# Half 0's first units of a state-space scan: dt of chunk 0 alone, B of units 0 and 1 from TensorE, rows of B and C in memory by pairs of chunks

### What is the reference?

```python
h = layernorm(x) * (1 + ca) + sa            # x: 512 x 128 per core
xc, z = h @ in_proj_w.T + in_proj_b         # two halves of 128
xs = silu(conv1d(xc, 4 taps))
B, C = xs @ B_w.T + B_b, xs @ C_w.T + C_b   # 512 x 32
dt = clip(softplus(xs @ dt_w.T + dt_b), 0.001, 0.2)
# for each t, 128 channels x 32 states:
state = clip(state * exp(dt * A) + dt * B * xs, -10, 10);  y = sum_n C * state
y = y * silu(z);  x = x + ga * layernorm(y @ out_w.T + out_b + h)
# then a layer of 16 experts, 2 chosen per row, and a shared one; x = x + gb * that
```

### What was edited?

- TensorE makes dt of chunk 0 (64 columns) first, then B and C, then dt of the other 192 columns; exp, ln and the sums follow in the same two parts.
- B of units 0 and 1 is spread over the partitions by TensorE from the rows of B in SBUF, and VectorE multiplies it by U.
- In memory B and C stand by pairs of chunks (two blocks of 128 steps). Of group 0 only B's second pair is loaded, and C comes in two transfers.
- Half 1's convolution is spread over the prologue. Its silu is taken out of it: GpSimd cuts the values at -80 (`xs`, unit 2), ScalarE takes exp(-x), GpSimd adds 1 (`xd`, unit 3), VectorE takes the reciprocal and GpSimd multiplies (`xr`, unit 4). B, C and dt of half 1 are made in unit 5 (`steps`), their store is in unit 6.
- The product of unit 0 stands behind the scan of unit 2. The modulation matmuls go from the prologue to unit 8, and clip, sums, centre and ratios of half 1 to units 8 to 11.

```diff
         if u < HALF:
-            out += [("d", u), ("seed", u)]
+            out += [("ub", 1)] * (u == 1) + [("d", u), ("seed", u)]
...
         if u == 1:
             out += [("ub", 2), ("ub", 3)]
-        elif u != 2 and u + 1 < NU:
+        elif u not in (0, 2) and u + 1 < NU:
             out += [("ub", u + 1)]
+        if u > 2:
+            out += [("prod", u - 1)]
         if u > 1:
-            out += [("prod", 0 if u == 2 else u - 1), ("wc", u)]
+            out += [("wc", u)]
...
         out += [("scan", u)]
         if u == 2:
-            out += [("prod", 1)]
+            out += [("prod", 0), ("prod", 1)]
...
-    items = [("exp", 0), ("ub", 0), ("steps", 1), ("exp", 1), ("ratios", 0)]
+    items = [("exp", 0), ("ub", 0), ("exp", 1), ("ratios", 0), ("inv", (0, 0))]
     w = EARLY_W
     for u in range(HALF):
-        beside = {0: [("inv", (0, j)) for j in range(SIZES[0])] + [("inv", (1, j)) for j in range(AHEAD)], 4: [("store_rows", 1), ("load_bias", 0)], 6: [("soft", 1)],
-                  7: [("clip", 1)], 8: [("mods", 0), ("sums", 1)], 9: [("guards", 0), ("centre", 1)], 10: [("bias", 0), ("ratios", 1)], 11: [("u", 1)], 12: [("brows", 0)],
+        beside = {0: [("inv", (0, j)) for j in range(1, SIZES[0])] + [("inv", (1, j)) for j in range(AHEAD)], 2: [("xs", 1)], 3: [("xd", 1)],
+                  4: [("load_bias", 0), ("xr", 1)], 5: [("steps", 1)], 6: [("store_rows", 1)], 7: [("soft", 1)],
+                  8: [("clip", 1), ("mods", 0)], 9: [("guards", 0), ("sums", 1)], 10: [("bias", 0), ("centre", 1)], 11: [("ratios", 1), ("u", 1)], 12: [("brows", 0)],
...
-        DT_PS = [EB[1][:, 0:TB], YSA[:, 0:TB]]
-        BC_PS = [EB[1][:, 512:512 + TB], YSA[:, TB:2 * TB]]
-        B0_PS = F[1][:, 0:SIZES[0] * CHUNK]
+        DT0_PS = F[0][:, 0:CHUNK]
+        DT_PS = [EB[1][:, 0:TB], F[0][:, 0:TB]]
+        BC_PS = [EB[1][:, 512:512 + TB], F[0][:, TB:2 * TB]]
+        B_PS = [F[1][:, 0:SIZES[0] * CHUNK], F[2][:, 0:SIZES[0] * CHUNK]]
...
-        BCD = nc.dram_tensor("bc_rows", (NB * 2 * N, TB), F32).ap()
+        BCD = nc.dram_tensor("bc_rows", (NB * PAIRS * 2 * N, PW), F32).ap()
...
+            pair = t[:, 0:n * TB].rearrange("p (h n t) -> p h n t", h=PAIRS, t=PW)[:, k // 2, :, :]
+            return pair[:, :, k % 2 * CHUNK:(k % 2 + 1) * CHUNK]
+
+        def inverse(t, n, k):
+
...
-            def rows(step, row0, tile):
+            def pairs(b):
+                return BCD[b * PAIRS * 2 * N:(b + 1) * PAIRS * 2 * N, :].rearrange("(h r) t -> h r t", h=PAIRS)
+
+            def rows(step, row0, tile, parts=slice(0, PAIRS)):
                 b, g = divmod(step, NG)
                 n0, n = FIRST[g], SIZES[g]
-                r0 = b * 2 * N + row0 + n0
-                src = BCD[r0:r0 + n, :].rearrange("n t -> (n t)")
-                return sp.dma_start(tile[:, 0:n * TB], src.unsqueeze(0).broadcast_to([P, n * TB]))
+                src = pairs(b)[parts, row0 + n0:row0 + n0 + n, :].rearrange("h n t -> h (n t)")
+                dst = tile[:, 0:n * TB].rearrange("p (h x) -> p h x", h=PAIRS)[:, parts, :]
+                return sp.dma_start(dst, src.unsqueeze(0).broadcast_to([P, parts.stop - parts.start, n * PW]))
...
-                sp.dma_start(BCD[b * 2 * N:(b + 1) * 2 * N, :], blk(BC, b)).then_inc(bc_stored[b], 16)
+                sp.dma_start(pairs(b).rearrange("h r t -> r h t"), blk(BC, b).rearrange("r (h t) -> r h t", h=PAIRS)
+                             ).then_inc(bc_stored[b], 16)
...
             store_rows(0)
-            for i in range(BRING):
+            rows(0, 0, Bt[0], slice(1, 2)).then_inc(b_loaded[0], 16)
+            rows(0, N, Ct[0], slice(0, 1)).then_inc(s("c_first"), 16)
+            rows(0, N, Ct[0], slice(1, 2)).then_inc(c_loaded[0], 16)
+            for i in range(1, BRING):
                 rows(i, 0, Bt[i]).then_inc(b_loaded[i], 16)
                 rows(i, N, Ct[i]).then_inc(c_loaded[i], 16)
...
-                if what == "ub" and i:
+                if what == "ub" and i > 1:
                     step, k, b, n0, n = where(i)
-                    pool.wait_ge(s("u_ready"), b + 1)
+                    pool.wait_ge(s("u_ready"), b + 2)
                     pool.wait_ge(b_loaded[step % BRING], 16 * (step // BRING + 1))
...
-                    pool.wait_ge(c_loaded[step % CRING], 16 * (step // CRING + 1))
+                    if i < KC // PAIRS:
+                        pool.wait_ge(s("c_first"), 16)
+                    else:
+                        pool.wait_ge(c_loaded[step % CRING], 16 * (step // CRING + 1))
                     r = chunk(Ct[step % CRING], n, k)
-                    gp.tensor_tensor(r, r, chunk(IV[step % IRING], n, k), ALU.mult).then_inc(s("wc_done"), 1)
+                    gp.tensor_tensor(r, r, inverse(IV[step % IRING], n, k), ALU.mult).then_inc(s("wc_done"), 1)
...
+                elif what == "xs":
+                    pool.wait_ge(s("conv_done"), i + 1)
+                    gp.tensor_scalar(om[:, :], blk(XS, i), -80.0, None, ALU.max).then_inc(s("xl_ready"), 1)
+                elif what == "xd":
+                    pool.wait_ge(s("xe_ready"), 1)
+                    gp.tensor_scalar(om[:, :], om[:, :], 1.0, None, ALU.add).then_inc(s("xd_ready"), 1)
+                elif what == "xr":
+                    pool.wait_ge(s("xr_ready"), 1)
+                    gp.tensor_tensor(blk(XS, i), blk(XS, i), om[:, :], ALU.mult).then_inc(s("xs_ready"), 1)
...
-            def steps(b):
-                pe.wait_ge(s("xs_ready"), b + 1)
...
+            def rows_ps(b):
                 cols = blk(XS, b)
                 mm(BC_PS[b][0:N, :], cst("wb")[:, 0:N], cols, start=True, stop=True)
                 mm(BC_PS[b][N:2 * N, :], cst("wc")[:, 0:N], cols, start=True, stop=True).then_inc(s("bc_ps"), 1)
-                mm(DT_PS[b], cst("wdt"), cols, start=True, stop=True).then_inc(s("dt_ps"), 1)
-
-            steps(0)
+
+            pe.wait_ge(s("xs_ready"), 1)
+            pe.wait_ge(s("hT_ready"), 3)
+            mm(DT0_PS, cst("wdt"), XS[:, 0:CHUNK], start=True, stop=True).then_inc(s("dt_ps"), 1)
+            rows_ps(0)
+            mm(DT_PS[0][:, CHUNK:TB], cst("wdt"), XS[:, CHUNK:TB], start=True, stop=True).then_inc(s("dt_ps"), 1)
             pe.wait_ge(s("xc_ready"), 2)
-            n = SIZES[0]
-            mm(B0_PS, col(B_B).broadcast_to([P, P]), ident[:, 0:n].unsqueeze(2).broadcast_to([P, n, CHUNK]), start=True,
-               stop=False, skip_group_check=True)
-            for j in range(n):
-                last = mm(B0_PS[:, j * CHUNK:(j + 1) * CHUNK], cst("wb")[:, j:j + 1].broadcast_to([P, P]), XS[:, 0:CHUNK],
-                          start=False, stop=j == n - 1, skip_group_check=True)
-            last.then_inc(s("b0_ps"), 1)
-            steps(1)
-            pe.wait_ge(s("ld_m2"), 16)
-            pe.wait_ge(s("hT_ready"), 3)
-            for m, src in enumerate((3, 4)):
-                mm(MODC_PS[:, m:m + 1], wmod_sb[:, src * D:(src + 1) * D], sct[:, 0:1], start=True, stop=True)
-            for m, src in enumerate((2, 5)):
-                last = mm(MODR_PS[:, m * D:(m + 1) * D], sct[:, :], wmod_sb[:, src * D:(src + 1) * D], start=True, stop=True)
-            last.then_inc(s("modr_ps"), 1)
+            pe.wait_ge(s("bc_ready"), 1)
+            for u in range(2):
+                for j in range(SIZES[0]):
+                    last = mm(B_PS[u][:, j * CHUNK:(j + 1) * CHUNK], ident[0:2 * N, j:j + 1].broadcast_to([2 * N, P]),
+                              BC[:, u * CHUNK:(u + 1) * CHUNK], start=j == 0, stop=j == SIZES[0] - 1, skip_group_check=True)
+                last.then_inc(s("b0_ps"), 1)
+            pe.wait_ge(s("z_ready"), 1)
...
 
                 for j in states:
                     last = mm(YSA[:, cols], y_order[:, :],
-                              Ct[step % CRING][:, j * TB + cols.start:j * TB + cols.stop],
+                              chunk(Ct[step % CRING], SIZES[step % NG], cols.start // CHUNK)[:, j, :] if cols.stop - cols.start == CHUNK
+                              else pair_row(step, j, cols.start // PW),
...
-                    if step == 0 and new:
-                        pe.wait_ge(s("dtv_ready"), 2)
-                        pe.wait_ge(s("bc_ready"), 2)
-                    elif new:
+                    if new and step:
...
+                elif what == "steps":
+                    pe.wait_ge(s("dtv_ready"), 1)
+                    pe.wait_ge(s("xs_ready"), i + 1)
+                    rows_ps(i)
+                    mm(DT_PS[i], cst("wdt"), blk(XS, i), start=True, stop=True).then_inc(s("dt_ps"), 1)
+                elif what == "mods":
+                    pe.wait_ge(s("dtv_ready"), 3)
...
-            xs(0)
+            act.wait_ge(s("conv_done"), 1)
+            A(blk(XS, 0), blk(XS, 0), ACT.Silu).then_inc(s("xs_ready"), 1)
             act.wait_ge(s("inp_ps"), 3)
             A(ZG[:, :], Z_PS[:, :], ACT.Silu, bias=col(IN_B + 1)).then_inc(s("z_ready"), 1)
-            xs(1)
```

(161 more changed lines are left out.)

5 lines of the change are left out of this document (removed).

### What did one profiled run look like?

One profiled execution on the slowest core, in us unless ns is written; L12 is line 12 of the kernel. 1 busy time (PEld: TensorE's weight loads), 2 busy tenths in 40 slices (PEclk: granted clock), 3 DMA queues, 4 the chain that ended last, 5 costly groups with the idle time before them and its releaser, 6 DMA issues.

```text
span 243.5 us, 3865 instructions; the slowest of 8 cores (238.1 to 243.5 us)
## 1 busy us (share of the span) xinstructions
PE 182.9 (75%) x1130; PEld 163.5 (67%) x1130; DVE 194.4 (80%) x371; ACT 154.4 (63%) x437; POOL 139.6 (57%) x154
## 2 busy tenths in 40 slices
PE   0785042553361699788999999999788699999993
PEld 0544042553251697677988788888687599999993
DVE  2468599999999998777999999999968357566665
ACT  2377899988786868465779786787609722423340
POOL 4200776889996933631977597969862014545500
PEclk9999659555578555979999999999999859999999
DMA  6308997699999999704243802620000000000000
GB/s 157 88 11 171 209 265 230 73 252 311 278 286 239 284 308 289 242 0 90 73 122 24 280 26 34 161 46 22 0 3 1 0 0 24 0 0 3 3 3 22
DMA packets 11205, 28.18 MB, mean 116 GB/s; under 512 B 3344, under 2 KB 5808, under 8 KB 11184
## 3 DMA queue, kind: packets, MB, share of 16 engines
q1 hardware_dynamic: 10576, 26.92, 41.8%
q10 hardware_dynamic: 608, 1.01, 1.8%
HBM read 27.52 MB, written 0.41 MB: 115 GB/s over the span
## 4 chain that ended last, share of the span: by engine, by line
PE 29%; POOL 20%; DVE 16%; issue 16%; DMA 11%; ACT 5%; SPq 0%; POOLq 0%; DVEq 0%; ACTq 0%
DMA Ct<-bc_rows 7%; POOL Ct L462 6%; POOL Bt L451 6%; DVE e L991 6%; PE y_sum L585 5%; PE e L642 3%; PE f L609 3%; PE y_sum L642 3%; PE f L604 3%; ACT W1H L831 3%; PE f L605 3%; POOL S L530 3%; PE f L615 2%; DMA GR<-gate_rows 2%; DMA X<-in_x 2%
## 5 line engine op out<-in xcount | busy, mean ns | idle before, releaser
L585 PE MATMUL y_sum<-Ct,y_order 128*128 128x128 f32 (+1 forms) x280 | 50.3, 343 | 39.4 <-DVE Ct L1001 39.4
L585 PEld LDWEIGHTS y_sum<-Ct,y_order 128*128 128x128 f32 x280 | 47.5, 252 | 43.2 <-DVE Ct L1001 30.5
L795 ACT ACTIVATE e<-CC,absA 128x128 f32<-128x128 f32 x217 | 65.6, 354 | 9.8 <-DVE Ct L1001 8.0
L991 DVE TENSOR_TENSOR_SCAN e<-DD,e 128x774 f32<-128x774 f32 (+1 forms) x34 | 63.6, 1870 | 0.3
L462 POOL TENSOR_TENSOR Ct<-Ct,IV 128x384 f32<-128x384 f32 (+1 forms) x40 | 42.1, 1054 | 17.8 <-ACT IV L809 16.3
L451 POOL TENSOR_TENSOR Bt<-Bt,U 128x384 f32<-128x384 f32 (+1 forms) x39 | 41.4, 1064 | 15.2 <-DMA Bt<-bc_rows 15.2
L615 PE MATMUL f<-h2T,WE 128*128 128x256 f32 x144 | 37.9, 386 | 0.0
L520 POOL TENSOR_TENSOR W1L<-WE,W1H 128x512 fp32r<-128x512 f32 x16 | 20.5, 1283 | 26.4 <-DVE HID L1091 19.8
L867 ACT ACTIVATE S<-f,WE 128x256 f32<-128x256 f32 x36 | 15.1, 470 | 29.4 <-PE f L609 29.4
L809 ACT ACTIVATE IV<-CC,negA 128x256 f32<-128x256 f32 x64 | 28.9, 496 | 0.5 <-ACT gT L849 0.5
L642 PE MATMUL y_sum<-WE,HID 128*128 128x128 f32 x208 | 27.9, 277 | 0.7 <-DVE HID L1086 0.5
(11 more groups left out here) (209 smaller groups left out, 304.3 us busy)
## 6 DMA issues: line engine op xcount, KB each, us to landing
WE<-in_wexp SPq DMA_DIRECT2D x18, 386.0 KB, 15.1
Bt<-bc_rows SPq DMA_DIRECT2D x6, 768.0 KB, 8.1
Ct<-bc_rows SPq DMA_DIRECT2D x6, 768.0 KB, 11.9
Bt<-bc_rows SPq DMA_DIRECT2D x4, 896.0 KB, 14.1
Ct<-bc_rows SPq DMA_DIRECT2D x4, 896.0 KB, 14.8
GR<-gate_rows SPq DMA_DIRECT2D x12, 128.0 KB, 3.5
GR<-gate_rows ACTq DMA_DIRECT2D x1, 512.0 KB, 4.7
cs<-in_consts SPq DMA_DIRECT2D x1, 336.0 KB, 3.9
```

Source lines behind the costliest of these rows:

```text
L585: last = mm(YSA[:, cols], y_order[:, :], Ct[step % CRING][:, j * TB + cols.start:j * TB + cols.stop], start=first and j == 0, stop=False, ...
L795: last = A(eb(i)[:, j * SEG + 1:(j + 1) * SEG].rearrange("p (t w) -> p t w", w=2), c, ACT.Exp, scale=absA[:, n0 + j:n0 + j + 1])
L991: own(V.tensor_tensor_scan(e, DD[i % 2][:, 0:n * SEG], e, 0.0, ALU.subtract, ALU.min))
```

### How fast was the old version?

| | |
|---|---|
| median of 3 runs | 242.56 us (241.81 to 243.98) |
| the profiled execution | 245.28 us, span of its slowest core 243.5 us |
| spans of the 8 cores | 238.1 to 243.5 us |
| VectorE busy | 194.4 us (80%) |
| TensorE busy | 182.9 us (75%) |
| ScalarE busy | 154.4 us (63%) |
| GpSimd busy | 139.6 us (57%) |
| DMA | 28.18 MB, mean 116 GB/s |
| chain that ended last, by engine | PE 29%, POOL 20%, DVE 16%, issue 16%, DMA 11%, ACT 5% |

### What was expected?

No single engine was taken to set the pace up to the fifth unit, VectorE from 37 us on. 1.6 us gained against 2.9 added, about half absorbed by idle time, gave near nothing: 242.4 us, range 240.0 to 244.6.

### What happened to the run time?

Slower: a run takes 3.4% more time than it did.

| | before | after |
|---|---|---|
| median | 242.92 us (241.81 to 243.98, 4 runs) | 254.23 us (250.67 to 260.46, 4 runs) |
| ratio | 1 | 1.0345, 95% interval 1.0266 to 1.0424 |
| spans of the 8 cores, profiled execution | 238.1 to 243.5 us | 243.4 to 248.8 us |
| transfers, packets | 28.18 MB, 11205 | 27.78 MB, 13781 |
| DMA in the chain that ended last | 11% | 20% |

The kernel is slower by 3.4%, some 8 us. The medians count every execution; the ratio leaves out the slow ones, of the kernel after 256.14 and 260.46 us, so it is smaller than the quotient of the medians.

The account below looks back on a forecast made before the run.

Parts of the forecast that it names:

- First scan 0.8 us earlier: Start of VectorE's scans: dt of chunk 0 alone and the exponentials behind it start the first scan some 0.8 us earlier.
- Second scan 1.9 us earlier: VectorE's second scan, in unit 1: expected 1.9 us earlier, as that unit needs no loaded B.
- ScalarE's table load: ScalarE in the prologue: the load at 15.83 no longer stands behind half 1's activation and starts about 1.3 us earlier.
- unit 1 had no wait: VectorE at unit 1: no loaded B is needed there, so its wait of 1.71 us goes.
- About 1.6 us of lead at unit 4: Unit 4 still waits for C, its inverses and the exponentials; about 1.6 us of lead is left there.
- The reciprocal: New VectorE work for half 1, 256 columns: 0.5 us if like the dt operation, up to 1.8 if like a scan.
- The stand of 1 us at unit 5: VectorE may stand about 1 us until GpSimd, its product behind unit 4's C, and TensorE have delivered.
- The idle time absorbs about half: VectorE from 37 us on: 2.2 us of idle time in 38 absorbs about half of the 2.9 us added.

### Why was the prediction wrong?

I forecast no difference, 242.4 us with a range of 240.0 to 244.6; measured were 254.23 us beside 242.92, ratio 1.0345 (1.0266 to 1.0424).

**The main cause: two stretches of memory exactly 32,768 bytes apart.** With the rows of B and C stored by pairs of chunks, every load from group 1 on reads, for each of the 128 partitions, one piece of 3,584 or 3,072 bytes from one block and one from the next, and the blocks are 64 rows x 512 bytes = 32,768 bytes apart. This layout alone, put into the kernel before, took 262.61 us beside 243.33. The same with six unused rows behind each block, a distance of 35,840 bytes, took 243.55 us beside 244.13 (ratio 0.9977, 0.9935 to 1.0019); the first load landed in 4.9 us instead of 10.9 on the slowest cores. In the whole change the same six rows brought the ratio from 1.0345 to 1.0106. In the changed kernel itself 118 to 200 GB/s were moved per core from 20 to 37 us, before 225 to 262; group 1's B landed 19.7 us after its issue instead of 13.8, GpSimd waited 6.37 us for it and VectorE 4.92. By the means over the cores the scan of unit 4 starts at 41.6 us, and at 36.4 with the distance changed: 5.2 us. At unit 19, the last of half 0, the changed kernel is 7.3 us behind the kernel before; 4.9 us of it go with the distance, 2.4 stay. The scatter goes too: the changed kernel took 250.67 to 260.46 us, with the unused rows 244.39 to 248.75. That the unused rows take the loss away is shown; by what mechanism in the memory, no run shows. Nor do the runs separate the distance between the blocks from the address at which the second one starts, as the unused rows shift both, and only one other distance was tried.

The Trainium skill, "DMA: Bandwidth & Descriptors", section "Latency and other measured facts", has a row on HBM row pitches at large powers of two, measured on copies between HBM tensors: 207 GB/s at a pitch of 512 KiB, 164 at 2 MiB, 103 at 4 MiB, and 214 again when 4 MiB are padded by 4 KiB; channel aliasing is given there as an inference. These traces agree in that a few KiB of padding bring the rate back (243 GB/s against 123 on the slowest cores). They differ in the size: by those figures a distance as small as 32 KiB would be harmless, and for these loads it was not.

**Step that failed: the loads were left out of the sum.** The prediction took the new layout to be free and never priced it, though before the change DMA was busy 0.99 of the time from 20 to 37 us, at 229 GB/s, and GpSimd's first product of B ended a wait of 14.70 us for that load. What it left at nothing cost 5.2 us at unit 4. In a stretch that transfers fill, their form is a term like any other. The mere size of the pieces would have been a small one: each load cut in two transfers of adjacent rows gave 1.0049 (1.0009 to 1.0088) at 227 GB/s.

**The early lead came, and larger than forecast.** "First scan 0.8 us earlier": 1.6 by the means over the cores. "Second scan 1.9 us earlier": 2.3. ScalarE's table load, forecast 1.3 us earlier, started at 14.26 us instead of 15.83, and unit 1 had no wait. That this wait was one for B was read rightly: the profile's row for it names an activation of ScalarE, but GpSimd's first product of B, which started at 24.67 us and takes 1 us, ended just before VectorE went on at 25.76. "About 1.6 us of lead at unit 4": with the distance changed the lead is 2.1 us at unit 3, and 0.2 at unit 4, behind the reciprocal. In the changed kernel itself it is 0.7 us at unit 3, and at unit 4 it has become a delay of 4.9.

**The reciprocal was taken too small.** I put about 1 us into the sum and 1.8 as its bound; it measured 1.75 us for 256 columns, and the step from the scan of unit 3 to that of unit 4 is 5.0 us with the distance changed, instead of 3.1 before. The Trainium skill, "VectorE: DVE Perf Modes", section "First, the fixed hardware budget", says that a reciprocal is an iterated divide with a repeat count of 8. The trace agrees that it is dearer than a simple operation of the same 256 columns: 1.75 us against 0.47 us for the dt operation.

**The stand of 1 us at unit 5 was right in size on half of the cores and only partly in its reason.** With the rows of B and C whole in memory, as before the change, it was 0.95 to 0.97 us on four cores and 0 to 0.20 on the others; in the changed kernel, where VectorE stands ahead of unit 4 instead, it was 0 on five cores and up to 0.87 on the others. I named GpSimd's product behind unit 4's C, and TensorE. With whole rows and half 1's silu back in the prologue, so that GpSimd has no part in it, VectorE waited 1.90 us on the slowest core for TensorE, which worked off 2.93 us of sums first. Though the reciprocal was gone, the ratio was 1.0121 (1.0045 to 1.0196), against 1.0156 (1.0118 to 1.0195) with it.

**"The idle time absorbs about half" was wrong.** VectorE's idle time of 2.2 us was not slack. With the distance changed a lead of 2.1 us at unit 3 became a delay of 1.1 at unit 5. These 3.1 us are nearly all what the forecast had added: the reciprocal's 1.75 us, 0.79 us of rows, and a stand of 0.45 in the mean over the cores. From unit 9 to unit 13 the step grew further, from 13.6 to 14.6 us: VectorE waits twice there for GpSimd before the change and five times after it, the three new waits being of 0.25 to 0.47 us, as GpSimd does its work for half 1 later. At unit 19 the delay is 2.4 us, and the time is 246.67 beside 244.13. This rest of about 1% is read from the traces alone; no run took it out.

### What carries over to other kernels?

When rows in memory are laid out anew, look at the distance between the stretches that one transfer reads in turn, and try a few unused rows between the blocks where it is a power of two: here 3 KB of padding brought the kernel with this layout from 262.61 to 243.55 us. A transfer that spreads a few kilobytes over 128 partitions is a term of the sum wherever DMA is near full. Work moved out of a prologue into a stretch in which an engine has no gap costs its whole duration there (here 1.75 us of reciprocal and 0.79 of rows), and also what stands in the queues of the engines that feed it.

### What was not expected of the hardware?

- Loads of B and C rows with pieces 32,768 bytes apart moved 120 to 174 GB/s per core from 20 to 37 us, with pieces 35,840 bytes apart 219 to 250 GB/s, at the same number and size of packets in the whole execution (13,893).
- Pieces of 3 to 4 KB from adjacent stretches moved 218 to 249 GB/s, as much as pieces of 6 to 7 KB (225 to 262).
- Half of group 0's B, 384 KB from a single stretch of 3 KB, landed 4.6 to 6.8 us after its issue in the changed kernel; the whole 768 KB took 4.3 to 7.2 us before. Half the bytes did not come sooner, and why stays open: with the unused rows it took 3.8 to 8.3 us. The load behind it, half of group 0's C and also a single stretch, landed after 9.2 to 10.7 us, and with the unused rows after 4.3 to 8.8. So this load was slow too, though it reads one block alone, with loads of the other block beside it.
- A reciprocal of 256 columns takes 1.74 to 1.75 us on VectorE, as long as a scan of 774 elements (1.77 us).
